# Second layer's scan and first layer's decaying attention: a changed order of four engines' work in a one-core vision tower

## The chip, the cores and the metric

The kernel runs on one core of one Trainium2 chip. The metric is device time in microseconds (us) of one execution. The core has TensorE (matmuls, "PE" in rows; "PEld" is its loading of weights), VectorE ("DVE"), ScalarE ("ACT"), GpSimd ("POOL") and SyncE ("SP"), which issues transfers. Each runs its own instructions in order and waits on semaphores for the others.

## The reference

A vision tower on 64 images of 36 tokens with 192 features, float32: patches, then four layers of a mixing step and a feed-forward step, with residuals. The change touches the mixing step of two layers.

Layer 0, decaying attention: for every image, q and k are elu+1 features of 64 columns; a forget gate gives f = log(1 + exp(-(xWf + b))), summed over the tokens and clipped to +-20; q is scaled by exp(-sum) and k by exp(+sum); scores q k are masked to be causal; the output is (scores v) / (row sum of scores + 1e-6).

Layer 1, a state scan: for each of 192 channels and 16 states, h[t] = a[t] h[t-1] + b[t] with a = exp(rate x delta) and b = delta x B[t]; y = h x C[t]; out = y Wout + bout, where y has 3072 columns; it is added to the residual.

## The kernel before

The program is a list of stages, each a block in which the five engines run their own streams; a barrier stands between stages, and SyncE prefetches the next stage's weights at the start of each (`load`). Tokens lie along the free axis, features on the partitions: 2304 tokens in GROUPS = 8 groups of N = 288 (8 images). A residual tile is 96 partitions x 2 halves.

**`decay_attention_block` (L527).** Two buffers j = 0, 1, each with four PSUM banks. A loop over four pairs of groups (L559 on TensorE, L600 on ScalarE, L630 on VectorE) does every step for both groups before the next step: TensorE forms products (q, k and gate, L565) and values (L571) of both groups, then scores of both (L579), then for both the sum of scores over ones (L587) and the weighted sums (L591). ScalarE takes Exp of the gate (L605), Exp of the negative part (L608), copies the values (L611), then Ln (L617) and the Exp of the clipped sum (L622). VectorE has min (L634), add (L638), elu (L642), scan (L648), clip (L651), scaling of q and k (L657, L659), mask (L664), and at the end add 1e-6 (L670), reciprocal (L673) and two products (L676) that write the output. Semaphores such as `qk`, `masked`, `sums`, `out` hand a group on; `out` frees PSUM for the products of the same buffer. GpSimd copies the input of a group (L553).

**`scan_block` (L1322).** 24 state chunks of 128 channels are worked in PAIRS = 12 pairs per group. For a pair p, TensorE spreads B (`spread_b`, L1358, AHEAD = 3 pairs ahead) and C (`spread_c`, L1366) over the partitions, ScalarE copies B out of PSUM (L1437) and takes Exp for a (L1453), GpSimd multiplies b (L1481), VectorE runs two scans (L1527) and the product with C (L1517) of the pair before. `out` (L1370) multiplies y of a pair by Wout: 128 output features accumulate in bank 6; the other 64 in bank 7, one half of the partitions for each chunk of the pair. So after 12 pairs the 192 outputs lie in three pieces of partitions that don't fit the residual's 96 x 2. ScalarE copies both banks (`accumulated`, L1424), TensorE moves rows with the identity and a selection matrix (`turn`, L1384, L1386) into the same banks, ScalarE copies them with the bias (`move`, L1431), GpSimd adds them to the residual (`add`, L1473). The order by hand in `group` on TensorE: the last pair's `out` of a group is issued at p == 0 of the next group, `turn` at p == 1, and at p == 2 TensorE waits for `moved` and issues the outputs of pairs 0 and 1. ScalarE's `accumulated` stands at p == 2, `move` at p == 3, each ahead of the Exps; GpSimd's `add` at p == 5.

Of the kernel before, what the change touches and what calls it, by code (L numbers as in the profile page):

```python
# [29 lines left out]
P = 96  # L30
# [496 lines left out]
def decay_attention_block(nc, m, w, load, x, dst):  # L527
# [13 lines left out]
    r4 = lambda a, k: a.rearrange("p (a b) -> p a b", a=k)  # L541
    with nc.Block() as block:
# [12 lines left out]
        @block.tensor  # L555
        def _(pe):
            pe.sem_inc(S["values"], 2)
            pe.wait_ge(m.loaded, m.due)
            with pe.Fori(0, GROUPS // 2) as i:  # L559
                for j in range(2):  # L560
                    g = 2 * i + j
                    pe.wait_ge(S["out"], g + 1)
                    for q, wt in enumerate((w["Wqk"], w["Wff"])):
                        for c in range(2):
                            last = nc.tensor.matmul(ps(j, q)[:, 0:N], wt[:, c, :], x[:, c, span(g, N)],  # L565
                                                    start=c == 0, stop=c == 1)
                    last.then_inc(S["products"], 1)
                    pe.wait_ge(S["copied"], g + 1)
                    for p in range(4):
                        for c in range(2):  # L570
                            last = nc.tensor.matmul(ps(j, 2 + p // 2)[0:PAIR, (p % 2) * D:(p % 2) * D + D],  # L571
                                                    s[f"x{j}"][:, c, p * PAIR:p * PAIR + PAIR], w["Wv"][:, c, :],
                                                    start=c == 0, stop=c == 1)
                    last.then_inc(S["values"], 1)
                for j in range(2):
                    g = 2 * i + j
                    pe.wait_ge(S["qk"], g + 1)
                    for p in range(4):
                        last = nc.tensor.matmul(ps(j, 0)[0:PAIR, p * PAIR:p * PAIR + PAIR],  # L579
                                                s[f"k{j}"][:, p * PAIR:p * PAIR + PAIR],  # L580
                                                s[f"q{j}"][:, p * PAIR:p * PAIR + PAIR], start=True, stop=True)
                    last.then_inc(S["scores"], 1)
                for j in range(2):
                    g = 2 * i + j
                    pe.wait_ge(S["masked"], g + 1)
                    pe.wait_ge(S["v_copied"], g + 1)
                    nc.tensor.matmul(ps(j, 3)[0:P, 0:N], m.ones[0:PAIR, 0:P],  # L587
                                     s[f"score{j}"].rearrange("p a b -> p (a b)"), start=True, stop=True)
                    for c in range(2):
                        for p in range(4):  # L590
                            last = nc.tensor.matmul(ps(j, 1 + c)[0:P, p * PAIR:p * PAIR + PAIR],  # L591
                                                    s[f"v{j}"][:, p, c * P:c * P + P], s[f"score{j}"][:, p, :],
                                                    start=True, stop=True)
                    last.then_inc(S["sums"], 1)

        @block.scalar
        def _(act):
            nc.scalar.preload_act_table_set(LOG_EXP)
            act.wait_ge(S["negb"], 1)
            with act.Fori(0, GROUPS // 2) as i:  # L600
                for j in range(2):
                    g = 2 * i + j
                    act.wait_ge(S["products"], g + 1)

                    nc.scalar.activation(s[f"forget{j}"], ps(j, 1)[:, 0:N], ACT.Exp, bias=s["negb"],  # L605
                                         scale=-1.0).then_inc(S["e"], 1)
                    act.wait_ge(S["min"], g + 1)
                    nc.scalar.activation(s[f"neg{j}"], s[f"neg{j}"], ACT.Exp).then_inc(S["exp"], 1)  # L608
                    act.wait_ge(S["values"], g + 3)
                    for q in range(2):  # L610
                        last = nc.scalar.activation(s[f"v{j}"][:, 2 * q:2 * q + 2, :],  # L611
                                                    r4(ps(j, 2 + q)[0:PAIR, 0:2 * D], 2), ACT.Copy)
                    last.then_inc(S["v_copied"], 1)
                for j in range(2):
                    g = 2 * i + j
                    act.wait_ge(S["u"], g + 1)
                    nc.scalar.activation(s[f"forget{j}"], s[f"forget{j}"], ACT.Ln).then_inc(S["log"], 1)  # L617
                for j in range(2):
                    g = 2 * i + j
                    act.wait_ge(S["clip"], g + 1)  # L620

                    nc.scalar.activation(s[f"cum{j}"], s[f"cum{j}"], ACT.Exp,  # L622
                                         scale=w["sign"]).then_inc(S["decay"], 1)
# [698 lines left out]
def scan_block(nc, m, w, load, delta, coef, rates):  # L1322
# [15 lines left out]
    with nc.Block() as block:  # L1338
        @block.sync
        def _(sp):  # L1340
            load(sp)
# [2411 lines left out]
```

## Time and profile before

| | us |
|---|---|
| three runs | 2727.55, 2731.86, 2739.22 |
| median | 2731.86 |
| profiled execution | 2728.09 |
| its span, first to last instruction | 2726.3 |
| mean granted clock of TensorE | 0.887 of 2.4 GHz |
| TensorE busy | 2216.0 (81%) |
| VectorE, ScalarE, GpSimd busy | 1295.8, 1074.7, 944.8 |
| decaying attention, first matmul to last division | 84.3 to 190.8 |
| scan, first matmul to last addition | 612.8 to 859.9 |

The span leaves 1.8 us of the execution's own time outside. A share of busy time over the span says little, as each stage has another limit; what counts is who waits for whom in the stage. In timeline rows an entry like [4.26 <-DVE scratch L659] is the idle time of that engine ahead of the instruction and what ended it. The granted clock is 1.0 at 2.4 GHz and 0.5 at 1.2 GHz.

### The profile page before, as it was taken

How to read it: one execution, taken by the hardware profiler on the slowest of the kernel's cores; microseconds unless marked ns; L12 is line 12 of the kernel's file. 1: busy time of each engine (PE TensorE's matmuls, PEld its weight loads, DVE VectorE, ACT ScalarE, POOL GpSimd, SP SyncE). 2: the span in 40 equal slices, each digit the busy share in tenths (PEclk: the TensorE clock that was granted, in tenths of full speed). 3: DMA queues.
4: the chain of work that ended last, by engine and by line, in shares of the span. 5: the costliest groups of instructions: out<-in, count | busy, mean ns of one | idle time of the engine just before them, and what ended most of it. 6: DMA issues, size and time to landing. Idle time of an engine off the chain costs nothing. (4 is left out here: it accounts for less than half of the span.)

```text
span 2726.3 us, 39098 instructions
## 1 busy us (share of the span) xinstructions
PE 2216.0 (81%) x10708; PEld 1468.3 (54%) x10708; DVE 1295.8 (48%) x2165; ACT 1074.7 (39%) x2327; POOL 944.8 (35%) x826
## 2 busy tenths in 40 slices
PE   7886897979998789897857777762999969993995
PEld 5663554434554557444423333341878747883884
DVE  2555612047886223216679999941111126773111
ACT  0325314256665222425666666541323224220332
POOL 0000301005662100000068888823434331554665
PEclk9778858978999889998879999965999979996997
DMA  4001201010000310100000000002555541001675
GB/s 139 19 16 34 63 1 58 13 49 1 0 0 1 96 51 0 36 4 10 5 1 0 0 0 0 0 26 68 177 159 170 149 110 45 9 10 37 173 180 139
DMA packets 88723, 139.66 MB, mean 51 GB/s; under 512 B 32749, under 2 KB 67431, under 8 KB 85324
## 3 DMA queue, kind: packets, MB, share of 16 engines
q1 hardware_dynamic: 67688, 121.05, 13.7%
q0 software_dynamic: 20960, 17.72, 4.2%
q8 instruction: 34, 0.56, 0.1%
q14 instruction: 41, 0.34, 0.1%
HBM read 113.07 MB, written 23.89 MB: 50 GB/s over the span
## 5 line engine op out<-in xcount | busy, mean ns | idle before, releaser
L3373 DVE TENSOR_TENSOR scratch<-scratch,psum 128x512 f32<-128x512 f32 (+1 forms) x116 | 73.9, 637 | 483.3 <-ACT scratch L3351 483.3
L2369 POOL TENSOR_TENSOR scratch<-scratch 128x864 f32<-128x864 f32 x128 | 257.5, 2014 | 30.8 <-DVE scratch L2423 27.9
L2423 DVE TENSOR_TENSOR_SCAN scratch<-psum,scratch 128x864 f32<-128x864 f32 x128 | 250.4, 1956 | 22.0 <-POOL scratch L2349 5.1
L1481 POOL TENSOR_TENSOR scratch<-full,scratch 128x576 f32<-128x576 f32 x96 | 134.8, 1405 | 267.2 <-ACT scratch L1437 244.0
L2322 ACT ACTIVATE psum<-full,rates 128x280 f32 (+1 forms) x384 | 170.4, 486 | 113.9 <-DVE scratch L2423 113.9
L3299 PE MATMUL psum<-scratch,full 128*128 128x256 f32 (+1 forms) x928 | 212.3, 372 | 0.0
L2248 PE MATMUL psum<-scratch,identity 128*128 128x512 f32 (+1 forms) x512 | 208.5, 532 | 0.0
L3299 PEld LDWEIGHTS psum<-scratch,full 128*128 128x128 f32 (+1 forms) x928 | 162.0, 188 | 39.2 <-issue 27.6
L3218 POOL DMA_INDIRECT scratch<-rows,scratch x108 | 103.6, 959 | 212.0 <-PE psum L3281 185.3
L3351 ACT ACTIVATE scratch<-psum 128x512 f32<-128x512 f32 (+1 forms) x116 | 64.6, 557 | 245.8 <-PE psum L3303 245.8
L3314 PE MATMUL psum<-full,scratch 128*128 128x192 f32 (+1 forms) x928 | 154.6, 326 | 0.0
L3236 POOL DMA_INDIRECT sums<-scratch x92 | 139.0, 1511 | 42.7 <-issue 20.1
L1527 DVE TENSOR_TENSOR_SCAN scratch<-psum,scratch 128x288 f32<-128x288 f32 x192 | 134.8, 744 | 35.4 <-ACT psum L1453 27.7
L3314 PEld LDWEIGHTS psum<-full,scratch 128*128 128x128 f32 (+1 forms) x928 | 149.7, 180 | 0.0
L2504 POOL DMA_INDIRECT pairs<-full x108 | 107.6, 997 | 113.9 <-DVE full L2721 83.7
L2548 PE MATMUL psum<-full,weights 96*116 (+1 forms) x576 | 127.4, 382 | 0.0
L2248 PEld LDWEIGHTS psum<-scratch,identity 128*128 128x128 f32 x512 | 89.5, 190 | 67.1 <-issue 61.9
L3303 PE MATMUL psum<-scratch,full 64*128 64x256 f32 (+1 forms) x928 | 121.7, 381 | 0.0
L2362 POOL TENSOR_TENSOR scratch<-full 128x864 f32 (+1 forms) x8 | 16.3, 2034 | 295.4 <-DVEq L2387 295.4
L232 PE MATMUL psum<-scratch,mean_weights 96*96 96x288 f32 x352 | 98.7, 438 | 22.4 <-ACT scratch L249 22.4
L2548 PEld LDWEIGHTS psum<-full,weights 96*116 96x116 f32 x576 | 104.8, 182 | 21.3
L2412 DVE TENSOR_TENSOR scratch<-scratch,psum 128x864 f32<-128x864 f32 (+1 forms) x128 | 112.8, 882 | 6.3 <-ACT scratch L2309 6.3
(492 smaller groups left out, 4317.6 us busy)
## 6 DMA issues: line engine op xcount, KB each, us to landing
full<-a_w SPq DMA_DIRECT2D x24, 1152.0 KB, 5.0
full<-f_Wgu SPq DMA_DIRECT2D x22, 696.0 KB, 5.4
full<-a_w SPq DMA_DIRECT2D x24, 576.0 KB
full<-f_W SPq DMA_DIRECT2D x16, 576.0 KB, 4.0
full<-f_Wdown SPq DMA_DIRECT2D x22, 348.0 KB
sums<-zeros SPq DMA_DIRECT2D x24, 288.0 KB
scratch<-patches SPq DMA_DIRECT2D x8, 864.0 KB, 4.6
full<-sums SPq DMA_DIRECT2D x24, 288.0 KB, 5.9
```

The lines of the kernel that those rows point to most:

```text
L1481: nc.gpsimd.tensor_tensor(s[f"b{p % 2}"], delta[:, part(p):part(p) + 1, span(i, N)].broadcast_to([128, 2, N]), s[f"bc{p % AHEAD}"], ALU.mu ...
L1527: nc.vector.tensor_tensor_scan(s[f"h{p % 2}"][:, e, :], a[e], s[f"b{p % 2}"][:, e, :], 0.0, ALU.mult, ALU.add).then_inc(S["scan"], 1)
L2248: last = nc.tensor.matmul(acc[:, lo:hi], m.identity[:], s[f"y{q % YS}"][:, lo:hi], start=False, stop=q == STATES - 1)
L2322: last = nc.scalar.activation(bl(a[q % 2][:, c * N:c * N + N])[:, :, 1:L], bl(dt[:, c, span(i, N)])[:, :, 1:L], ACT.Exp, scale=rates[:, c, ...
L2369: nc.gpsimd.tensor_tensor(s[f"b{q % 2}"], s["dtx"], s[f"bc{q % 2}"].broadcast_to([128, C, N]), ALU.mult).then_inc(S["b"], 1)
L2412: nc.vector.tensor_tensor(by_chunk(s[f"y{q % YS}"])[:, 0:own, :], s[f"h{q % 2}"][:, 0:own, :], m.psum[:, 7:8, 0:N].broadcast_to([128, own, ...
L2423: nc.vector.tensor_tensor_scan(flat(s[f"h{q % 2}"]), a[q % 2], flat(s[f"b{q % 2}"]), 0.0, ALU.mult, ALU.add).then_inc(S["scan"], 1)
L2548: last = nc.tensor.matmul(up(n)[:, b, q * TWO:q * TWO + TWO], each[:, c, k * chunk:k * chunk + chunk], x[:, c, span(i, TWO)], start=c == 0 ...
L3236: nc.gpsimd.indirect_dma_start(out=sums[j], in_=s[f"y{j}"][:, h, :], in_offset=None, compute_op=ALU.add, out_offset=bass.IndirectOffsetOnA ...
L3299: nc.tensor.matmul(out(q, a), wt[:, q, cols(a)], x[:, 0, :], start=a == 0, stop=False)
L3303: last = nc.tensor.matmul(out(q, a), wt[half, 2, cols(a)], x[half, 1, :], start=False, stop=a == 1)
L3314: last = nc.tensor.matmul(m.psum[0:HALF, 6 + j, h * D:h * D + D], s[f"hidden{j}"][:, k, h * HALF:h * HALF + HALF], wb[f"wd{j}"][:, k, :], ...
```

## The change

In the decaying attention the two groups no longer go in lockstep. A helper `staggered` writes the order: a first step, then `both(g, j)` seven times, then a last step. TensorE's `both` forms products of the next group, scores of this one, values of the next, sums of this one. ScalarE runs a whole `step` of the next group, then `inverse` of this one: Ln(sum + 1e-6) and Exp(-that) in place of VectorE's add and reciprocal. VectorE interleaves likewise and ends with `divide`, three products, because the weighted sums now lie in bank 2 except a last quarter of the second half, which lies beside the sum in bank 3. The wait for `out` moves from the products to the values.

In the scan `turn`, `select` and `move` go. ScalarE's `accumulated` evacuates each bank with the bias in one step, at p == 3 behind the Exps. SyncE then issues three transfers from SBUF to SBUF that move the rows to where the residual has them (the second copy of the 64 features into a tile `second`, whose first 32 partitions are zero), and GpSimd adds the three pieces in three additions of 288 columns. A group's last two output pairs are issued at p == 0 and 1 of the next group, none at p == 2, and two at p == 3. The bias is laid out for 128 partitions.

```diff
+    def summed(j, c, p):
+        bank, at = (3, N) if c and p == 3 else (2, c * N + p * PAIR)
+        return ps(j, bank)[0:P, at:at + PAIR]
+    def staggered(engine, first, both, last):
+        first(0, 0)
+        with engine.Fori(0, GROUPS // 2 - 1) as i:
+            both(2 * i, 0)
+            both(2 * i + 1, 1)
+        both(GROUPS - 2, 0)
+        last(GROUPS - 1, 1)
...
+            def products(g, j):
+                for q, wt in enumerate((w["Wqk"], w["Wff"])):
+                    for c in range(2):
+                        last = nc.tensor.matmul(ps(j, q)[:, 0:N], wt[:, c, :], x[:, c, span(g, N)],
+                                                start=c == 0, stop=c == 1)
+                last.then_inc(S["products"], 1)
+            def values(g, j):
+                pe.wait_ge(S["copied"], g + 1)
+                pe.wait_ge(S["out"], g + 1)
+                for p in range(4):
+                    for c in range(2):
+                        last = nc.tensor.matmul(ps(j, 2 + p // 2)[0:PAIR, (p % 2) * D:(p % 2) * D + D],
+                                                s[f"x{j}"][:, c, p * PAIR:p * PAIR + PAIR], w["Wv"][:, c, :],
+                                                start=c == 0, stop=c == 1)
+                last.then_inc(S["values"], 1)
+            def scores(g, j):
+                pe.wait_ge(S["qk"], g + 1)
+                for p in range(4):
+                    last = nc.tensor.matmul(ps(j, 0)[0:PAIR, p * PAIR:p * PAIR + PAIR],
+                                            s[f"k{j}"][:, p * PAIR:p * PAIR + PAIR],
+                                            s[f"q{j}"][:, p * PAIR:p * PAIR + PAIR], start=True, stop=True)
+                last.then_inc(S["scores"], 1)
+            def sums(g, j):
+                pe.wait_ge(S["masked"], g + 1)
+                pe.wait_ge(S["v_copied"], g + 1)
+                nc.tensor.matmul(ps(j, 3)[0:P, 0:N], m.ones[0:PAIR, 0:P],
+                                 s[f"score{j}"].rearrange("p a b -> p (a b)"), start=True, stop=True)
+                for c in range(2):
                     for p in range(4):
+                        last = nc.tensor.matmul(summed(j, c, p), s[f"v{j}"][:, p, c * P:c * P + P],
+                                                s[f"score{j}"][:, p, :], start=True, stop=True)
+                last.then_inc(S["sums"], 1)
+            def first(g, j):
+                products(g, j)
+                values(g, j)
+            def both(g, j):
+                products(g + 1, 1 - j)
+                scores(g, j)
+                values(g + 1, 1 - j)
+                sums(g, j)
+            def last(g, j):
+                scores(g, j)
+                sums(g, j)
+            staggered(pe, first, both, last)
...
+            def step(g, j):
+                act.wait_ge(S["products"], g + 1)
+                nc.scalar.activation(s[f"forget{j}"], ps(j, 1)[:, 0:N], ACT.Exp, bias=s["negb"],
+                                     scale=-1.0).then_inc(S["e"], 1)
+                act.wait_ge(S["min"], g + 1)
+                nc.scalar.activation(s[f"neg{j}"], s[f"neg{j}"], ACT.Exp).then_inc(S["exp"], 1)
+                act.wait_ge(S["u"], g + 1)
+                nc.scalar.activation(s[f"forget{j}"], s[f"forget{j}"], ACT.Ln).then_inc(S["log"], 1)
+                act.wait_ge(S["clip"], g + 1)
+                nc.scalar.activation(s[f"cum{j}"], s[f"cum{j}"], ACT.Exp, scale=w["sign"]).then_inc(S["decay"], 1)
+                act.wait_ge(S["values"], g + 3)
+                for q in range(2):
+                    last = nc.scalar.activation(s[f"v{j}"][:, 2 * q:2 * q + 2, :],
+                                                r4(ps(j, 2 + q)[0:PAIR, 0:2 * D], 2), ACT.Copy)
+                last.then_inc(S["v_copied"], 1)
+            def inverse(g, j):
+                act.wait_ge(S["sums"], g + 1)
+                nc.scalar.activation(s[f"den{j}"], ps(j, 3)[0:P, 0:N], ACT.Ln, bias=m.eps[0:P, 1:2]).then_inc(S["den"], 1)
+                act.wait_ge(S["den"], g + 1)
+                nc.scalar.activation(s[f"den{j}"], s[f"den{j}"], ACT.Exp, scale=-1.0).then_inc(S["recip"], 1)
+            def both(g, j):
+                step(g + 1, 1 - j)
+                inverse(g, j)
+            staggered(act, step, both, inverse)
...
+            def divide(g, j):
+                dve.wait_ge(S["recip"], g + 1)
+                first, rest = 3 * PAIR, g * N + 3 * PAIR
+                nc.vector.tensor_tensor(dst[:, 0, span(g, N)], ps(j, 2)[0:P, 0:N], s[f"den{j}"], ALU.mult)
+                nc.vector.tensor_tensor(dst[:, 1, bass.ds(g * N, first)], ps(j, 2)[0:P, N:N + first],
+                                        s[f"den{j}"][:, 0:first], ALU.mult)
+                nc.vector.tensor_tensor(dst[:, 1, bass.ds(rest, PAIR)], ps(j, 3)[0:P, N:N + PAIR],
+                                        s[f"den{j}"][:, first:N], ALU.mult).then_inc(S["out"], 1)
+            def first(g, j):
+                gates(g, j)
+                decays(g, j)
+                scaled(g, j)
+            def both(g, j):
+                gates(g + 1, 1 - j)
+                mask(g, j)
+                decays(g + 1, 1 - j)
+                scaled(g + 1, 1 - j)
+                divide(g, j)
+            def last(g, j):
+                mask(g, j)
+                divide(g, j)
+            staggered(dve, first, both, last)
...
+            with sp.Fori(0, GROUPS) as i:
+                sp.wait_ge(S["acc"], 2 * i + 2)
+                own_wait(sp, S["sp_turn"])
+                sp.dma_start(s["moved"][0:128 - P, :], s["acc"][P:128, 0, :]).then_inc(S["moved"], 16)
+                sp.dma_start(s["moved"][128 - P:P, :], s["acc"][0:D - 128, 1, :]).then_inc(S["moved"], 16)
+                sp.dma_start(s["second"][128 - P:P, :], s["acc"][D - 128:128, 1, :]).then_inc(S["moved"], 16)
+                sp.wait_ge(S["sum"], 3 * i + 4)
+                own_wait(sp, S["sp_turn"])
...
-                    if p == 0 and not first:
-                        out(i - 1, PAIRS - 1)
-                    if p == 1 and not first:
-                        turn(i - 1)
-                    if p == 2 and not first:
-                        pe.wait_ge(S["moved"], 2 * i)
-                    if p == 2:
+                    if p < 2 and not first:
+                        out(i - 1, PAIRS - 2 + p)
+                    if p == 3 and not first:
+                        pe.wait_ge(S["acc"], 2 * i)
+                    if p == 3:
                         out(i, 0)
-                    if p >= 2:
-                        out(i, p - 1)
+                    if p >= 3:
+                        out(i, p - 2)
...
-            def accumulated(g):
+            def accumulated(g, first):
                 act.wait_ge(S["out"], PAIRS * g + PAIRS)
-                nc.scalar.activation(s["acc"], m.psum[:, 6:8, 0:N], ACT.Copy).then_inc(S["acc"], 1)
-            def move(g, first):
-                act.wait_ge(S["turned"], g + 1)
                 if not first:
-                    act.wait_ge(S["sum"], g)
-                for c in range(2):
-                    nc.scalar.activation(s["turned"][:, c, :], m.psum[0:P, 6 + c, 0:N], ACT.Identity,
-                                         bias=w["bout"][:, c:c + 1]).then_inc(S["moved"], 1)
+                    act.wait_ge(S["sum"], 3 * g + 1)
+                for k in range(2):
+                    own_wait(act, S["act_turn"])
+                    nc.scalar.activation(s["acc"][:, k, :], m.psum[:, 6 + k, 0:N], ACT.Identity,
+                                         bias=w["bout"][:, k:k + 1]).then_inc(S["acc"], 1)
...
-                    if p == 2 and not first:
-                        accumulated(i - 1)
-                    if p == 3 and not first:
-                        move(i - 1, second)
                     for e in range(2):
                         act.wait_ge(S["scan"], 2 * at + e + 1)
                         own_wait(act, S["act_turn"])
                         nc.scalar.activation(bl(a[e])[:, :, 1:L], bl(delta[:, part(p), span(i, N)])[:, :, 1:L],
                                              ACT.Exp, scale=rates[:, 2 * p + e:2 * p + e + 1]).then_inc(S["a"], 1)
+                    if p == 3 and not first:
+                        accumulated(i - 1, second)
...
-                pool.wait_ge(S["moved"], 2 * g + 2)
-                own_wait(pool, S["pool_turn"])
-                h = m.h[:, :, span(g, N)]
-                nc.gpsimd.tensor_tensor(h, s["turned"], h, ALU.add).then_inc(S["sum"], 1)
+                pool.wait_ge(S["moved"], 48 * g + 48)
+                for c, part in ((0, s["acc"][0:P, 0, :]), (1, s["moved"]), (1, s["second"])):
+                    pool.wait_ge(S["sum"], 3 * g + (3 if part is s["second"] else 1))
+                    own_wait(pool, S["pool_turn"])
+                    h = m.h[:, c, span(g, N)]
+                    nc.gpsimd.tensor_tensor(h, part, h, ALU.add).then_inc(S["sum"], 1)
```

## Rows read from the trace of the kernel before

**Rows 1.** Windows: each engine's busy time, granted clock, DMA share, GB/s.

```profile
101.70:115.30 13.60, 13.51 (x60) 10.99 (x59) 8.08 (x13) 0.26 (x1) 0.00 (x0) 0.51 0.00 0
...
1040.00:1080.00 40.00, 40.00 (x281) 32.68 (x280) 9.16 (x20) 9.39 (x22) 2.66 (x4) 1.00 0.00 0
```

**Rows 2.** Timeline of the decaying attention, TensorE: start, us, engine, line, tiles, count, idle.

```profile
84.32 4.12 PE L565 MATMUL psum<-full,weights 96*128 x8 [3.55 <-DVEq L627]
...
88.23 4.26 PE L571 MATMUL psum<-weights,scratch 96*72 96x192 f32 x16
...
92.33 2.10 PE L565 MATMUL psum<-full,weights 96*128 x8
...
94.27 2.76 PE L571 MATMUL psum<-weights,scratch 96*72 96x192 f32 x16
...
101.29 2.18 PE L579 MATMUL psum<-scratch 64*72 64x72 f32 x16 [4.26 <-DVE scratch L659]
...
103.40 1.27 PE L587 MATMUL psum<-scratch,ones 72*96 72x288 f32 x2
...
110.80 4.20 PE L565 MATMUL psum<-full,weights 96*128 x8
...
136.06 4.20 PE L565 MATMUL psum<-full,weights 96*128 x8
```

**Rows 3.** The same timeline: the last division, and the next stage's first matmul.

```profile
189.97 0.82 DVE L676 TENSOR_TENSOR full<-psum,scratch 96x288 f32 x2 [0.16 <-DVE scratch L673]
...
191.94 4.63 PE L226 MATMUL psum<-full,mean_weights 96*96 x9 [4.60 <-PEq L60]
```

**Rows 4.** Timeline of the retention stage, TensorE.

```profile
1044.53 1.20 PE L1815 MATMUL psum<-scratch 96*72 96x72 f32 x16
...
1049.21 2.88 PE L1826 MATMUL psum<-scratch 72*96 72x72 f32 x32
```

**Rows 5.** Groups by line: busy us, mean ns, idle before and what ended it.

```profile
L256 ACT ACTIVATE scratch<-psum,eps 96x288 f32<-96x288 f32 x88 | 42.6, 484 | 7.2 <-PE psum L232 6.9
...
L258 ACT ACTIVATE scratch<-scratch 96x288 f32<-96x288 f32 x88 | 39.0, 443 | 2.9
...
L673 DVE RECIPROCAL scratch<-scratch 96x288 f32<-96x288 f32 x8 | 15.6, 1950 | 0.3
```

**Rows 6.** Timeline of the scan around one change of groups, and its end.

```profile
706.89 0.42 PE L1366 MATMUL psum<-coef,scratch 96*128 x2
...
708.00 0.73 DVE L1517 TENSOR_TENSOR scratch<-scratch,psum 128x576 f32<-128x576 f32 x1
...
709.09 0.42 PE L1366 MATMUL psum<-coef,scratch 96*128 x2
...
712.38 0.42 PE L1366 MATMUL psum<-coef,scratch 96*128 x2 [0.78 <-DVE scratch L1517]
...
715.89 1.41 POOL L1473 TENSOR_TENSOR residual<-scratch,residual 96x576 f32 x1
...
716.39 0.42 PE L1366 MATMUL psum<-coef,scratch 96*128 x2
...
720.41 1.40 DVE L1527 TENSOR_TENSOR_SCAN scratch<-psum,scratch 128x288 f32<-128x288 f32 x2 [0.20 <-ACT psum L1453]
...
854.99 0.65 ACT L1424 ACTIVATE scratch<-psum 128x576 f32<-128x576 f32 x1 [6.20 <-PE psum L1377]
...
858.50 1.39 POOL L1473 TENSOR_TENSOR residual<-scratch,residual 96x576 f32<-96x576 f32 x1 [10.72 <-ACT scratch L1431]
```

**Rows 7.** Transfers: issues by line, KB each, us to landing; one row of SyncE's timeline.

```profile
full<-sums SPq DMA_DIRECT2D x24, 288.0 KB, 5.9
...
full<-adapter_logits SPq DMA_DIRECT2D x3, 9.0 KB, 1.7
...
scratch<-score_rows SPq DMA_DIRECT2D x1, 9.0 KB, 2.6
...
453.30 0.59 SPq L210 DMA_DIRECT2D full<-full  x1
```

More of the change, by code:

```diff
@@ L558, in _ @@
             pe.wait_ge(m.loaded, m.due)
[L559 to L563, printed above, removed]
-                        for c in range(2):
[L565 to L568, printed above, removed]
-                    for p in range(4):
[L570 to L594, printed above, removed]
@@ L599, in _ @@
             act.wait_ge(S["negb"], 1)
[L600 to L623, printed above, removed]
@@ new lines, in gates @@
+            def gates(g, j):
+                dve.wait_ge(S["products"], g + 1)
+                nc.vector.tensor_scalar(s[f"neg{j}"], ps(j, 0)[:, 0:N], 0.0, None, ALU.min).then_inc(S["min"], 1)
+                dve.wait_ge(S["e"], g + 1)
+                nc.vector.tensor_scalar(s[f"forget{j}"], s[f"forget{j}"], 1.0, 1e6, ALU.add, ALU.min
+                                        ).then_inc(S["u"], 1)
+                dve.wait_ge(S["exp"], g + 1)
+                nc.vector.scalar_tensor_tensor(out=s[f"elu{j}"], in0=ps(j, 0)[:, 0:N], scalar=0.0,
+                                               in1=s[f"neg{j}"], op0=ALU.max, op1=ALU.add).then_inc(S["elu"], 1)
@@ new lines, in mask @@
+            def mask(g, j):
+                dve.wait_ge(S["scores"], g + 1)
+                nc.vector.tensor_tensor(s[f"score{j}"], r4(ps(j, 0)[0:PAIR, 0:N], 4),
+                                        w["causal"].rearrange("p (a b) -> p a b", a=1)
+                                        .broadcast_to([PAIR, 4, PAIR]), ALU.mult).then_inc(S["masked"], 1)
+            def divide(g, j):
[6 more added lines that the diff above has]
+                                        s[f"den{j}"][:, first:N], ALU.mult).then_inc(S["out"], 1)
@@ L1379, in out @@
                 last.then_inc(S["out"], 1)
-            def turn(g):
-                pe.wait_ge(S["acc"], g + 1)
-                nc.tensor.matmul(m.psum[0:P, 6, 0:N], m.identity[:, 0:P], s["acc"][:, 0, :], start=True, stop=True)
-                for k in range(2):
-                    last = nc.tensor.matmul(m.psum[0:P, 7, 0:N], s["select"][:, k, :], s["acc"][:, k, :],
-                                            start=k == 0, stop=k == 1)
-                last.then_inc(S["turned"], 1)
             def group(i, first, final):
@@ L1413, in _ @@
             group(GROUPS - 1, False, True)
+            out(GROUPS - 1, PAIRS - 2)
             out(GROUPS - 1, PAIRS - 1)
-            turn(GROUPS - 1)
         @block.scalar
@@ L3504, in program @@
               lambda w, load: rates_block(nc, m, w, load, x, m.act(4, 2, 128), coef, rates))
-        stage({"Wout": (128, (24, D), F32, a["a1_Wout"]), "bout": (P, (2,), F32, a["a1_bout"]),
+        stage({"Wout": (128, (24, D), F32, a["a1_Wout"]), "bout": (128, (2,), F32, a["a1_bout"]),
                "pick": (96, (32,), F32, a["c_pick"])},
```

82 lines of the change are left out of this document (22 added, 60 removed).

## The prediction

> **What bounds the kernel now.** I read the slices of the page first, then the windows of the two stages that the diff touches, then their timelines. The program is a row of stages with a barrier between them, so each is judged alone. The first stage, the decaying attention, runs from 84.3 us to the last division at 190.8 [rows 2, 3], 106.5 us; the second, the scan, from 612.8 to 859.9, 247 us. No other stage has an instruction changed.
>
> In the decaying attention TensorE shows busy in long stretches (13.51 of 13.60 us), but at a granted clock of 0.51 [rows 1], so its matmuls take twice as long. Two groups are run in lockstep, and TensorE sits idle 4.3 us while VectorE and ScalarE work out the gates of both (101.29 [rows 2]); right after that gap the clock stands at 1.2 GHz, for 14 of the 25 us of a pair. The repeating piece is 110.80 to 136.06, 25.3 us for two groups.
>
> In the scan TensorE is the bound. Call "slot p" what TensorE does for channel pair p: spread C of p, spread B of p+3, then one output pair. A plain slot is 709.09 - 706.89 = 2.2 us [rows 6]. Two slots of twelve are longer: slot 1, 709.09 to 712.38 (3.29, with the turn and the wait for the evacuation), and slot 2, 712.38 to 716.39 (4.01, two output pairs). 10 x 2.204 + 3.29 + 4.01 = 29.34 us a group.
>
> **Decaying attention, the stagger.** In the new order TensorE does products(g+1), scores(g), values(g+1), sums(g). Work per group at 2.4 GHz: products 94.27 - 92.33 = 1.94 [rows 2]; values 2.7 (from 94.27 on [rows 2]); scores 0.6, half of 16 small matmuls in 1.20 [rows 4]; the sum over ones 0.5 (2 of the records of which the products have 8 in 1.94); weighted sums 1.4, half of 2.88 [rows 4]. Sum 7.1 us; I add 0.1 for wait points: 7.2.
>
> Does anything else take longer? Take the start of products(g+1) as 0. They end at 2.15. By the timeline of [rows 2] VectorE's gates take 1.45 and its mask 0.45: masked at 4.05, while sums(g) begin only at 5.3, so that wait is covered. Log, scan, clip, Exp and scaling end at 6.8, before scores(g+1) at 9.1. The sums end at 7.2. The inverse, which the change moves from VectorE to ScalarE, is Ln 0.48 and Exp 0.44 instead of add 0.45 and reciprocal 1.95 [rows 5]; with 0.2 for its own wait it ends at 8.3. The division is three pieces instead of two; two cost 0.82 [rows 3], the short third about 0.2 more: 1.0, out at 9.4. Queued behind that on VectorE are the gates of g+2 (ready 9.35), and on TensorE values(g+2) wait for it, which could start at 9.7. The slack is 0.3: this is the thinnest cover, and each 0.1 beyond it costs 0.1 per group. ScalarE holds about 3.7 us and VectorE 4.7 per group, both under 7.2. The same table set serves both functions, as before, so no table load is added. What is late next is TensorE itself.
>
> The stage then: first products and values as now, 84.3 to 92.3 at 1.2 GHz; 7 x 7.2 = 50.4; the last group alone 0.6 + 0.5 + 1.9 + 0.2 + 1.1 + 1.1 = 5.4. End at 148.1 instead of 190.8: **-42.7**. This needs full clock once warm. The evidence is the retention stage, with the same mixture of wide matmuls and 72-column ones and no gap: clock 1.00 and PE busy 40.00 of 40.00 us [rows 1]. I take no gain for the norm stage behind; its first matmul now starts 1.1 us after the division [rows 3], at half clock; if the clock stayed up it would gain up to 2.5.
>
> The Trainium skill ("TensorE: Matmul & The Clock Gate", section "A second HAM failure mode: psum-queue depth-cycling") speaks against it: short idles between groups of matmuls that cycle PSUM banks can make the clock oscillate. By that rule the stage would land at the mixed case below, about -22; by the retention row it doesn't.
>
> **Scan.** Removed per group: the turn on TensorE (6 matmul records, about 1.5 us) and its wait for ScalarE (about 0.5), i.e. slot 1 goes from 3.29 to 2.2: -1.09. The slot with two output pairs is now slot 3 (4.01, unchanged) and slot 2 has none, 0.5 us of work. Slot 3 can't begin before VectorE's product of pair 2. In a plain slot the product starts 1.1 after the slot and takes 0.73 (708.00 against 706.89 [rows 6]), so slot 2 lasts 1.9 instead of 2.2: -0.3. Together **-1.4** per group, bounds 0 (TensorE keeps waiting) and -2.9 (no idle at all).
>
> ScalarE's evacuation is now two operations of about 0.49 behind the Exps of pair 3 instead of one of 0.65 ahead of them. It begins at 0.1 after slot 2 starts and ends at 1.1. Behind it waits the copy of pair 5, 0.35 us late; the Exp has that much slack before its scan, so I take 0 (bounds 0 to 0.35).
>
> The new wait is on GpSimd. SP waits for the evacuation (1.1), then issues three transfers, each 0.6 long on its queue (as L210, also SBUF to SBUF [rows 7]): third issue starts at 2.5. The trace has no landing for this kind; the nearest rows are 1.7 (9 KB to SBUF) and 2.6 us; the far one 5.9 for 288 KB [rows 7]. I take 2.0: small and undisturbed, as no other traffic runs here. Landed at 4.5 after slot 2 starts. Queued on GpSimd behind that wait are the three additions (2.4: 0.8 each, since half of the 1.39 for twice the width is 0.7 (858.50 [rows 6]) and a part is fixed) and then b of pair 6 (1.4), ready at 8.4. Now the addition starts 3.5 after slot 2 (715.89 - 712.38) and pair 6's scan 8.0 after it (720.41) [rows 6]; in the new order slots 2 and 3 take 0.3 less, so the scan is wanted at 7.7. It comes 0.7 late; the product behind it has 0.4 slack (2.2 - 1.1 - 0.7) before the next slot waits for it. Cost **+0.3** per group, bounds 0 (landing up to 1.6) and +4 (landing 5.9). SP's queue has nothing else in it until the next stage.
>
> Per transition -1.1, seven of them: -7.7. The start saves the four setup operations: -0.4. The end costs: two output pairs behind the last slot instead of one, +1.7; after it evacuation, transfers and additions 1.0 + 0.2 + 1.3 + 2.0 + 2.4 = 6.9 instead of 4.9 (854.99 to 859.9, the addition being 1.4 [rows 6]): +2.0. Scan: -7.7 - 0.4 + 3.7 = **-4.4**.
>
> **Sum.** -42.7 - 4.4 = -47.1 against the profiled execution's 2728.1: 2681.0. The median of the runs shown is 3.8 above that execution; I put the new median 2 above: **2683**.
>
> **Rivals.**
> A, the clock oscillates in the decaying attention. For: it does so now. Against: it falls only behind the 4.3 us gap [rows 1, 2]. Half of the groups at half clock: a group there is 3.9 + 4.0 + 1.1 + 3.7 = 12.7 us (84.32 to 88.23 to 92.33; 2.18 / 2; 103.40 to 110.80 halved [rows 2]), the mean 10, so 7 x 2.8 = 20 us back: 2703.
> B, half clock throughout, that is, the overlap is had but the matmuls stay slow: 7 x 12.7 + 92.3 + 7 = 188: only -2.8 there, 2724, no measurable change.
> C, the transfers land late, 3.9 instead of 2.0 (halfway to the 5.9 of the large ones [rows 7]): 7 x 1.9 + 1.9 = 15 us back: 2698.
> D, the other side: GpSimd's wait behind the transfers takes over the scan. Each us of landing beyond 2 costs 8 us (seven groups and the end); all 47 us are gone at 2.0 + 5.9 = 7.9 us, and at 10 us the kernel is at 2747. Against: even the 288 KB row is at 5.9, the small ones at 1.7 and 2.6 [rows 7].
> E, the stagger doesn't overlap: the inverse's wait on ScalarE holds the next gates, and a group takes its whole chain, some 10 us, at full clock: 2703 as in A.
>
> **Chances.** Forecast 0.73; C 0.09; A and E together 0.08; B 0.07; D 0.03. The forecast's own range: down to 2670 (period 7.0, landing 1.7, the norm stage's 2.5, TensorE's scan idle gone), up to 2692 (period 8.0: +5.6; evacuation +0.35 a group). With C the range is 2670 to 2701. A measurement of this kernel tells about 0.5%, 13.7 us, from no change: faster (under 2718) 0.90, same 0.07 (B), slower 0.03 (D).
>
> **What would show each step.** Right: in the profile after, TensorE without a gap over 1 us between 84 and 145 us, clock 1.0 from about 91 us on; first norm matmul behind the division at 149 instead of 191.9; reciprocal gone, ScalarE Ln/Exp at 0.48/0.44; evacuations in the scan 27.9 to 28.3 us apart, with slots 2.2, 1.9, 4.0 (slots 1 to 3); transfers landing about 2 us after issue; GpSimd's addition at 4.5 after slot 2 starts. Wrong: clock 0.5 windows between 95 and 145; VectorE idle before the divisions with TensorE waiting for "out"; the scan of pair 6 waiting for GpSimd by more than 1 us; slot 2 as long as 2.2.

## The result and the profile after

The changed kernel takes **2695.1 us** at the median of 4 executions (2689.2 to 2696.2), the kernel before 2732.3; ratio 0.9855, 95% interval 0.9833 to 0.9878. The profiled execution takes 2689.2 (span 2687.4), against 2681.0 in the sum. The forecast was 2683, with a range of 2670 to 2701. The median lies in that range, but 12 above the forecast and outside the forecast's own part of the range, which ended at 2692: only rival C, transfers that land late, had carried it to 2701, and seven of the eight sets of transfers landed in time. So the hit owes something to luck. One of the two halves came out with the wrong sign.

Between the first matmuls of stages, which the timelines of TensorE show, the time moved as follows (profiled executions, us; "decay alone" and "scan alone" hold one half of the change each, "one pair a slot" is the better version below):

| | before | changed | changed, again | decay alone (2 traces) | scan alone | one pair a slot (2 traces) |
|---|---|---|---|---|---|---|
| decaying attention | 107.6 | 67.4 | 67.5 | 66.2, 66.2 | 107.2 | 66.2, 67.4 |
| eight stages between | 420.9 | 412.1 | 422.1 | 425.3, 425.4 | 420.3 | 412.2, 412.0 |
| scan | 248.2 | 252.0 | 252.4 | 248.1, 248.1 | 250.6 | 235.3, 235.3 |
| three stages ahead of the mamba scan | 148.4 | 154.4 | 148.5 | 154.1, 154.1 | 148.3 | 154.3, 154.3 |
| all else, to the end of the span | 1801.2 | 1801.5 | 1799.3 | 1799.0, 1799.2 | 1800.8 | 1799.3, 1798.1 |

The decaying attention gave 40.2 (forecast 42.7), the scan lost 3.8 (forecast: gained 4.4). The rest, -2.5 together, is in stages that the diff doesn't touch. These rows show where the changed kernel's scan begins and where the stage behind it does:

```profile
561.96 0.64 PE L1416 MATMUL psum<-coef,scratch 96*128 96x288 bf16 x2 [10.34 <-DVE scratch L1544]
...
813.94 6.48 PE L226 MATMUL psum<-residual,mean_weights 96*96 x16 [8.47 <-PEq L60]
```

**Decaying attention.** Windows of the changed kernel; columns as in [rows 1].

```profile
95.00:142.00 47.00, 46.31 (x329) 38.55 (x327) 29.01 (x69) 24.20 (x53) 4.10 (x5) 1.00 0.00 1
142.00:157.00 15.00, 10.96 (x34) 7.58 (x35) 4.08 (x10) 3.74 (x6) 0.00 (x0) 0.54 0.20 69
```

Its timeline: one group, then the last two.

```profile
104.34 2.15 PE L578 MATMUL psum<-full,weights 96*128 x8
...
105.07 0.44 ACT L655 ACTIVATE scratch<-scratch 96x288 f32<-96x288 f32 x1
105.67 0.45 DVE L707 TENSOR_TENSOR full<-psum,scratch 96x288 f32 x1 [1.68 <-ACT scratch L655]
...
106.33 0.22 DVE L710 TENSOR_TENSOR full<-psum,scratch 96x72 f32 x1
...
106.42 0.73 PE L595 MATMUL psum<-scratch 64*72 64x72 f32 x8
...
107.08 2.82 PE L587 MATMUL psum<-weights,scratch 96*72 96x192 f32 x16
...
111.57 2.15 PE L578 MATMUL psum<-full,weights 96*128 x8
...
140.58 0.73 PE L595 MATMUL psum<-scratch 64*72 64x72 f32 x8
142.50 0.44 DVE L700 TENSOR_TENSOR scratch<-psum,weights 72x288 f32<-72x288 f32 x1
142.99 1.27 PE L603 MATMUL psum<-scratch,ones 72*96 72x288 f32 x2 [1.68 <-DVE scratch L700]
144.06 2.73 PE L607 MATMUL psum<-scratch 72*96 72x72 f32 x16
148.50 0.22 DVE L710 TENSOR_TENSOR full<-psum,scratch 96x72 f32<-96x72 f32 x1
149.83 7.43 PE L226 MATMUL psum<-full,mean_weights 96*96 x16 [3.04 <-PEq L60]
```

Where the windows of before showed a clock of 0.51 over matmuls that filled 13.51 of 13.60 us [rows 1], the whole of 95 to 142 us is now at 1.00. A group takes 111.57 - 104.34 = 7.23 us against 25.3 for two. The division ends and frees the output at 106.55, 2.2 after the products start; TensorE gets to the values, which need it, only at 107.08. So the thin cover holds, by 0.5. Only the last group is off: its mask (142.50) stands behind the division of the group before on VectorE, TensorE is idle 1.68, and the weighted sums run at half clock, 1.2 GHz (2.73 us; 1.50 in the groups before).

**Scan.** Timeline of the changed kernel from slot 2 of a group (its evacuation starts at 689.14):

```profile
688.86 0.42 PE L1424 MATMUL psum<-coef,scratch 96*128 x2
...
690.79 0.42 PE L1424 MATMUL psum<-coef,scratch 96*128 x2 [1.27 <-DVE scratch L1557]
...
691.40 0.59 SPq L1398 DMA_DIRECT2D scratch<-scratch  x1
...
693.76 1.55 POOL L1518 TENSOR_TENSOR residual<-scratch,residual 96x288 f32 x2 [1.54 <-DMA scratch<-scratch]
...
694.80 0.42 PE L1424 MATMUL psum<-coef,scratch 96*128 x2
...
695.58 0.79 POOL L1518 TENSOR_TENSOR residual<-scratch,residual 96x288 f32 x1 [0.27 <-POOL residual L1518]
...
696.34 2.77 POOL L1526 TENSOR_TENSOR scratch<-full,scratch 128x576 f32<-128x576 f32 x2
...
697.01 0.42 PE L1424 MATMUL psum<-coef,scratch 96*128 x2
...
697.86 1.40 DVE L1567 TENSOR_TENSOR_SCAN scratch<-psum,scratch 128x288 f32<-128x288 f32 x2 [1.69 <-POOL scratch L1526]
...
699.97 0.42 PE L1424 MATMUL psum<-coef,scratch 96*128 x2 [0.69 <-DVE scratch L1557]
...
702.22 0.42 PE L1424 MATMUL psum<-coef,scratch 96*128 x2
...
704.47 0.42 PE L1424 MATMUL psum<-coef,scratch 96*128 x2
```

Slots 2 and 3 last 1.93 and 4.01, as forecast. Then GpSimd waits 1.54 for the transfers, pair 6's scan waits 1.69 for GpSimd (697.86), and the slot from 697.01 lasts 2.96. The later slots of the group last 2.25, where [rows 6] had 2.20. Evacuations are 29.0 apart (29.34 before, 28.3 at most in the forecast). A scan of pair 6 that waits more than 1 us for GpSimd was one of the signs of being wrong that the prediction named. The landing itself is as assumed:

```profile
scratch<-scratch SPq DMA_DIRECT2D x16, 72.0 KB, 2.0
```

### The profile page after: what moved, and what is told of

The parts are those of the page before. It is cut to its first block and busy times, and to the rows that moved or that the text cites. A ratio compares the mean times of both kernels' runs of the same rounds, so it can differ in the third digit from the quotient of the medians.

```text
span 2687.4 us, 39148 instructions
## 1 busy us (share of the span) xinstructions
PE 2181.2 (81%) x10660; PEld 1443.3 (54%) x10660; DVE 1278.2 (48%) x2154; ACT 1080.8 (40%) x2335; POOL 953.5 (35%) x842
## 5 line engine op out<-in xcount | busy, mean ns | idle before, releaser
L1567 DVE TENSOR_TENSOR_SCAN scratch<-psum,scratch 128x288 f32<-128x288 f32 x192 | 134.8, 743 | 31.1 <-POOL scratch L1526 11.0
L2544 POOL DMA_INDIRECT pairs<-full x108 | 107.6, 997 | 114.1 <-DVE full L2761 83.9
L2288 PEld LDWEIGHTS psum<-scratch,identity 128*128 128x128 f32 x512 | 89.6, 191 | 67.4 <-issue 62.0
```

The lines of the kernel that those rows point to most:

```text
L1567: nc.vector.tensor_tensor_scan(s[f"h{p % 2}"][:, e, :], a[e], s[f"b{p % 2}"][:, e, :], 0.0, ALU.mult, ALU.add).then_inc(S["scan"], 1)
L2288: last = nc.tensor.matmul(acc[:, lo:hi], m.identity[:], s[f"y{q % YS}"][:, lo:hi], start=False, stop=q == STATES - 1)
```

## Experiments

**The two halves alone.** Each kernel holds one half of the diff.

> The decaying attention of the changed kernel with the scan of the kernel before. Theory (the whole gain is the decaying attention's, the scan part costs a little): the stage takes 42 us less, nothing else moves: 2732.3 - 42 = 2690, so about 4 us under the whole change (2695.1), and evacuations in the scan 29.34 apart. Rival (the scan part does gain its 4.4, and the 10 us missing from the forecast are lost by other stages): 2695.1 + 4.4 = 2699.5.

> The scan of the changed kernel with the decaying attention of the kernel before. Theory: 2732.3 + 3.6 = 2736, evacuations 29.0 apart, the scan's matmuls to its last GpSimd addition 250.7 us instead of 247.1. Rival (the 3.6 is an accident of one execution, with its one stretch at half clock; the part gains as forecast): 2732.3 - 4.4 = 2728.

Scan alone: median 2731.5 against 2727.8, ratio 1.0018 (1.0004 to 1.0032), evacuations 29.04 apart. Its scan takes 2.4 more than before in the table (3.6 expected). That is no gain but a small loss, as the theory has it. Decaying attention alone: median 2696.0 against the same 2727.8, 31.8 less; ratio 0.988 (0.9866 to 0.9895). That is the rival's difference (32.8) and not the theory's (42), but it doesn't come from the rival's cause: the stage is 41.4 shorter, the scan is as before (248.1), and what is lost lies elsewhere, as the eight stages between take 425 and the three ahead of the mamba scan 154. Run again with that question:

> The decaying attention alone a second time. Its first trace has the decaying attention 41.4 us shorter than before and the scan as before, but the span only 33.6 shorter: norm to rates 424 us where other traces have 412, and the three stages ahead of the mamba scan 154 where others have 148. Theory (which of these an execution gets is no property of the kernel): over more executions it also falls below 2690, the median 2684 to 2692. Rival (the scan of the kernel before keeps the later stages in their longer form, so the new scan has an indirect gain that hides its own loss): all executions at 2694 to 2698 again, with 424 and 154 in the trace.

Median 2695.8 against 2730.8, ratio 0.9853 (0.9828 to 0.9878), the same stage times in the trace, yet 2 of 6 executions at 2682.0 and 2686.5, of which there is no trace. The median is the rival's, the two short executions the theory's. So it stays open whether the rest of the program prefers its longer form with this kernel. The halves don't add up to the whole either: +3.7 with -31.8 or -35.0 is -28 or -31, and the whole change is at -37.2. That the new scan has an indirect gain would fit this, but isn't shown.

**What repeats.** The changed kernel a second time:

> The changed kernel itself a second time, with a trace of its own, to see which of its stages repeat. Theory (what the unedited stages between the decaying attention and the scan and behind the scan gain or lose, -8 and +9 us, is where half clock happens to fall in one execution and is no effect of the change): these stages differ by several us from the first trace, while the decaying attention (period 7.23) and the scan (29.0) repeat within 0.1 per group. Rival (they are a consequence of the change): they repeat within 1 us. Time about 2695 by both.

Median 2691.4. Period 7.23 and evacuations 29.04 apart repeat; the eight stages between take 422.1, not 412.1, and the three later ones 148.5, not 154.4. So these stages move by 10 and 6 us between executions of one kernel, here in opposite directions. They also move one without the other: the kernel with the later landing (below) has 412.1 with 148.5. What decides between the two forms isn't shown.

**Is it GpSimd's wait?** Two ways to take pair 6 out of it. First the three additions are moved as they are:

```diff
-                    if p == 5 and not first:
+                    if p == 8 and not first:
                         add(i - 1)
```

> The changed kernel with GpSimd's three additions of a group after pair 8's product instead of after pair 5's: it no longer stands waiting for the transfers while VectorE wants b of pair 6. Theory (the wait in GpSimd's queue is what keeps a group at 29.0): the 2.0 us idle of TensorE ahead of the 12-pair group's pair 7 goes, down to what the additions themselves take from pair 9 on (3.9 us beside 0.8 us of room per pair): evacuations 28.0 to 28.4 apart, 2695.1 - 7 x 0.8 = 2689.5. Rival (VectorE's chain of two scans and a product, 2.245 a pair, bounds the group and takes up whatever is freed): 29.0 apart, 2695.

Then they are taken apart:

```diff
+            AT = (5, 7, 9)
...
-            def add(g):
-                pool.wait_ge(S["moved"], 48 * g + 48)
-                for c, part in ((0, s["acc"][0:P, 0, :]), (1, s["moved"]), (1, s["second"])):
+            def add(g, k):
+                c, part = ((0, s["acc"][0:P, 0, :]), (1, s["moved"]), (1, s["second"]))[k]
+                if k == 0:
+                    pool.wait_ge(S["acc"], 2 * g + 2)
+                else:
+                    pool.wait_ge(S["moved"], 48 * g + 48)
...
-                    if p == 5 and not first:
-                        add(i - 1)
+                    if p in AT and not first:
+                        add(i - 1, AT.index(p))
```

> The changed kernel with the three additions one by one: the one that needs no transfer after pair 5's product, waiting only for the evacuation, the others after pairs 7 and 9; at the end of the scan the first of them runs beside the transfers. Theory (the wait in GpSimd's queue): each fits into the 0.8 us of room of a pair, so evacuations 27.9 to 28.2 apart, and 1.5 off the end: 2695.1 - 7 - 1.5 = 2686.5. Rival (VectorE's chain bounds the group): 29.0 apart and 1.5 off the end: 2693.5.

Moved in one piece: 28.8 apart, where 28.0 to 28.4 were expected, ratio 0.9834 (0.9809 to 0.9859). Taken apart: **28.0** apart (the sum's own slots, 10 x 2.204 + 1.93 + 4.01 = 27.98), ratio 0.9807 (0.9793 to 0.9821), median 2680.3, which is 6 under the expected 2686.5. Two evacuations with the additions taken apart:

```profile
642.19 0.89 ACT L1475 ACTIVATE scratch<-psum,weights 128x288 f32<-128x288 f32 x2 [0.32 <-PE psum L1435]
...
670.19 0.89 ACT L1475 ACTIVATE scratch<-psum,weights 128x288 f32<-128x288 f32 x2 [0.33 <-PE psum L1435]
```

The rival, a bound by VectorE at 29.0, falls. With the additions moved in one piece the size was missed: they wait for no transfer, but their 2.5 us in one piece still make a scan wait 1.05. Timeline of that kernel:

```profile
655.28 1.55 POOL L1518 TENSOR_TENSOR residual<-scratch,residual 96x288 f32 x2
...
657.76 2.77 POOL L1526 TENSOR_TENSOR scratch<-full,scratch 128x576 f32<-128x576 f32 x2
...
659.29 1.41 DVE L1567 TENSOR_TENSOR_SCAN scratch<-psum,scratch 128x288 f32<-128x288 f32 x2 [1.05 <-POOL scratch L1526]
```

**Wait or work, and how much per us of landing.** Two doses of the wait, the additions in their old place. The first kernel leaves the three transfers out, so its output lacks the moved rows:

```diff
-                sp.dma_start(s["moved"][0:128 - P, :], s["acc"][P:128, 0, :]).then_inc(S["moved"], 16)
-                sp.dma_start(s["moved"][128 - P:P, :], s["acc"][0:D - 128, 1, :]).then_inc(S["moved"], 16)
-                sp.dma_start(s["second"][128 - P:P, :], s["acc"][D - 128:128, 1, :]).then_inc(S["moved"], 16)
...
-                pool.wait_ge(S["moved"], 48 * g + 48)
+                pool.wait_ge(S["acc"], 2 * g + 2)
```

> The changed kernel without the three transfers: GpSimd's additions stay after pair 5 and wait for the evacuation alone, the moved rows are zeros (so rows 96 to 191 of the second layer's output lack their sum). It prices the wait apart from the additions. Theory: the additions begin as soon as b of pair 5 is done, 3.4 us after slot 2 starts instead of 4.9; b of pair 6 is ready at 7.45, before VectorE wants it at 7.7: evacuations 28.0 apart as with the additions spread, and 3 us off the end: 2693 - 7.3 - 3 = 2683. Rival (the additions' own 2.6 us in one piece are the cost, not the wait): 28.6 or more apart, 2687.

```diff
+                sp.dma_start(s["spare"][128 - P:P, :], s["acc"][0:D - 128, 1, :]).then_inc(S["ahead"], 16)
+                sp.wait_ge(S["ahead"], 16 * i + 16)
                 sp.dma_start(s["moved"][0:128 - P, :], s["acc"][P:128, 0, :]).then_inc(S["moved"], 16)
```

> The changed kernel with one more transfer of a part of acc, to a tile that nobody reads, whose landing SyncE awaits before it issues the three: their data land one issue-to-landing later, 2.0 to 2.3 us by the trace. Theory (GpSimd's wait behind the transfers holds pair 6, and its slack is used up): each us of it goes through, evacuations 29.0 + 2.1 = 31.1 to 31.4 apart, seven groups and the end: 8 x 2.1 to 2.4 = 17 to 19 us, 2693 + 18 = 2711. Rival (part of the wait is hidden by work that TensorE and VectorE still have ahead): under 30.2 apart, under 2702. A third: the longer idle of TensorE in every group brings half clock with it, over 32 apart and over 2718.

Without the transfers evacuations are 27.98 apart and the scan takes 238.4:

```profile
656.84 0.89 ACT L1472 ACTIVATE scratch<-psum,weights 128x288 f32<-128x288 f32 x2 [0.33 <-PE psum L1432]
...
684.83 0.89 ACT L1472 ACTIVATE scratch<-psum,weights 128x288 f32<-128x288 f32 x2 [0.33 <-PE psum L1432]
```

So behind pair 5, around the slot where VectorE is idle 0.8, the additions cost nothing; the wait does. (The whole is at 2692.8, not 2683. Its data differ, and the last expert stage takes 206.7 instead of 191.1, so only its scan can be read.) With the later landing they are 31.1 and 31.0 apart in two gaps, 2.0 more for one landing more. In four gaps with half clock in them they are 32.3 to 32.6 apart. The median is 2709.0 for 2711 expected. So the theory's price holds, and the third case, half clock, comes on top in most groups. A group of that kernel, and one behind it, as windows:

```profile
634.40:665.40 31.00, 26.95 (x145) 14.24 (x144) 24.23 (x37) 18.50 (x38) 19.01 (x16) 1.00 0.03 9
665.50:697.80 32.30, 28.31 (x146) 14.94 (x145) 25.05 (x37) 18.41 (x38) 19.07 (x16) 0.95 0.03 8
```

**A better version.** What is left in a group is TensorE's idle time of 1.3 in slot 2. On top of the additions taken apart:

```diff
-                    if p == 3 and not first:
+                    if p == 2 and not first:
                         pe.wait_ge(S["acc"], 2 * i)
-                    if p == 3:
-                        out(i, 0)
-                    if p >= 3:
+                    if p >= 2:
                         out(i, p - 2)
```

> Builds on the kernel with the additions spread: TensorE now takes one output pair in every slot. The wait for the evacuation and output pair 0 stand in slot 2, where TensorE was idle 1.29 us, and no slot has two. Theory (once GpSimd's wait is gone TensorE bounds a group, 28.0 us, so work moved into its idle time is gained until VectorE's 12 x 2.245 = 26.9 us ends it): slot 2 takes 3.0, the other eleven 2.2, evacuations 27.2 apart: 7 x 0.8 = 5.6 off, 2680.3 - 5.6 = 2674.7. Rival (VectorE's chain already bounds a group, since it needs spread C in slot 3 0.95 us later now): 28.0 apart, 2680.

> The kernel with one output pair in every slot a second time. Its profile had the scan 6.4 us shorter than with the additions spread alone, but the two medians are alike (2681.4 and 2680.3). Theory (its scan repeats at 27.27 a group, and the unedited stages between, 9 to 12 us apart in the traces so far, decide which of two clusters, 2669 and 2682, an execution falls in): scan 235 us again within 1, time between 2669 and 2682. Rival (in the other executions the scan itself is longer, half clock falling into it): the scan in this trace is 238 or more whenever the time is near 2682.

TensorE's timeline there, slots 2 and 3:

```profile
628.19 0.42 PE L1424 MATMUL psum<-coef,scratch 96*128 x2
628.45 0.41 PE L1416 MATMUL psum<-coef,scratch 96*128 x2
629.41 1.24 PE L1432 MATMUL psum<-scratch,weights 128*128 128x288 f32 x4 [0.56 <-ACT scratch L1473]
630.58 0.71 PE L1435 MATMUL psum<-scratch,weights 128*64 128x288 f32 x4
631.22 0.42 PE L1424 MATMUL psum<-coef,scratch 96*128 x2
...
633.42 0.42 PE L1424 MATMUL psum<-coef,scratch 96*128 x2
```

Slot 2 takes 3.0, the next 2.2, evacuations are 27.27 apart and the scan takes 235.3 in both traces. Medians 2681.4 (ratio 0.9823, 0.9809 to 0.9836) and 2671.5 (ratio 0.9789, 0.9771 to 0.9808); over the 12 executions of both, 2664.5 to 2683.3, it is 2674. It beats both kernels. That it beats the additions taken apart alone (2680.3) is shown by the traces of the scan, 6.4 us, and not by the times: the first median lies 1 above, the second 9 below. Both traces are of executions at 2669; what is longer in those near 2682, and so the rival of the second run, stays open.

**What holds the decaying attention up.** The inverse goes back to VectorE, and the stagger stays:

> The changed kernel with the inverse of the decaying attention back on VectorE (add and reciprocal in front of the division), the stagger kept. Theory (the division's end sets TensorE's values two groups on, slack 0.5 us in the trace): sums end, 0.45 + 0.1 + 1.95 + 1.04, so the output is free 1.7 us later than now, 1.2 beyond the slack: period 8.4 instead of 7.23, at full clock, 7 x 1.2 + 1.5 at the end = 10 us more, 2705. Rival (TensorE's idle of 1.2 us per group brings the half clock back, as the 4.3 us did in the kernel before): period 10 or more, 20 us more, 2715. Third: the cover is wider than the trace tells, 7.2 and 2697.

```profile
106.96 1.95 DVE L697 RECIPROCAL scratch<-scratch 96x288 f32<-96x288 f32 x1
...
110.09 2.79 PE L587 MATMUL psum<-weights,scratch 96*72 96x192 f32 x16 [1.01 <-DVE full L703]
```

TensorE now waits 1.01 for the division. The period is 8.28 (8.4 expected), the stage takes 75.4, and the clock is 1.00 from 95 to 140 us; median 2700.5, ratio 0.9892. The changed kernel's stage took 67.4 or 66.2, by how long it starts at half clock, so moving the inverse is worth 8 to 9 of the stage's 40 us, and 1 us of idle per group didn't bring half clock.

Then TensorE gets less to do: this kernel leaves out half of the matmuls of products and values.

> The changed kernel with half of the matmuls of the decaying attention's products and values left out (only the first half of the channels is contracted), so TensorE has 2.5 us less per group to do. Theory (TensorE's 7.1 us of work is the period now; VectorE's gates to scaling, 4.7, and its division, 1.0, come next): period 5.8 to 6.2 at full clock, the stage some 10 us shorter, 2685. Rival 1 (a chain of waits sets the 7.2 and TensorE only fills it): period 7.2. Rival 2 (TensorE's new idle time brings half clock): period 7 or more with the granted clock well under 1 between 95 and 140 us.

Its windows, ahead of and behind the fall of the clock at 116 us:

```profile
95.00:113.00 18.00, 15.44 (x114) 11.78 (x112) 13.23 (x33) 9.46 (x24) 3.00 (x3) 1.00 0.00 0
...
118.00:150.00 32.00, 27.78 (x119) 21.78 (x119) 11.72 (x31) 11.19 (x23) 0.00 (x0) 0.50 0.05 20
```

First come periods of 5.9 and 6.2 at full clock (products at 93.56, 99.42, 105.63, 111.84): TensorE's work was the bound at 7.2, as the theory says. Then come 37 us at half clock and a period of 9.4 (119.64 to 129.06): rival 2. With a third less matmul work the stage gains only 3 to 4 us, 63.5 for 66.2 or 67.4. (Its output data differ, and the expert stages with them, so its median isn't comparable.)

## Why the prediction was right, and where not

- **Period 7.2 at full clock:** 7.23, at 1.00. Rivals A, B and E fall. Removing TensorE's work shortens the period, so it was the bound, as the sum said.
- **Cover of the division, 0.3:** 0.5. With the inverse back on VectorE it is gone, which costs 8 to 9 us.
- **The last group, "5.4":** mis-sized. From the last but one group's sums (140.5) to the last division (148.7) it takes 8.2. The sum left out that the mask stands behind a division on VectorE, and that behind the 1.68 us gap the sums run at half clock. These 2.8 more are what is missing from -42.7. No gain in the norm stage: right, its first matmuls run at half clock.
- **The Trainium skill's rule** ("TensorE: Matmul & The Clock Gate", section "A second HAM failure mode: psum-queue depth-cycling"): in the changed kernel, with 46.31 of 47.00 us busy, the trace doesn't agree, as the clock stays at 1.00. With half of the products and values left out and the same cycling of banks it agrees in part: the clock falls in mid-stage, but once, and stays down.
- **Slots 1 to 3 of the scan:** 2.2, 1.9, 4.0 all measured, and 28.0 a group with the additions taken apart or the transfers left out.
- **"Cost +0.3 per group":** the step that failed. It measured 29.04 - 28.0 = 1.04. The last transfer lands 4.6 after slot 2 starts (691.40 + 2.0) for 4.5 forecast, but the additions start 0.3 behind it, at 4.9; they take 2.6 instead of 2.4, and the hand-over to VectorE 0.1. So pair 6's scan starts 9.0 after slot 2 (697.86 - 688.86). It is wanted at 7.7, so it is 1.3 late instead of 0.7; less 0.5 of slack that leaves 0.76 more over slots 3 to 5 (9.18 against 8.42 with the additions taken apart). The remaining 0.3 had no term: once late, VectorE's own pace of 2.25 a pair, above TensorE's 2.20, sets the six slots up to the end of the group, 6 x 0.045. Over seven groups the step misses 7 x 0.74 = 5.2 of the scan's 8.2.
- **The end, +3.7:** evacuation to last addition takes 812.6 - 805.6 = 7.0 for 6.9 forecast. What came on top is in the transitions: one of 29.8 with half clock in it, 0.8 more, and the seventh, 1.7 more, where GpSimd waited 3.24 for the transfers instead of 1.54 and the whole of that went through (29.57 against 27.91 in the scan alone). With the 5.2 that is 7.7 of the 8.2. Rival D's price, each us of landing costs one per group, is confirmed by the later landing (2.0 for 2.0).
- **"No other traffic runs here":** wrong for the seventh set of transfers. Of the five traces with the changed scan as it is, three (changed, changed again, reciprocal back) have its third transfer land after 3.5 to 3.7 us instead of 2.0. In each of these a packet of the queue that loads instructions runs between issue and landing; in the changed kernel it takes 2.7% of 16 engines' 3.73 us, or 1.6 us of one DMA engine. In the other two (scan alone, half products) no such packet lies there, and the transfer lands after 2.1. The lateness (1.7, 1.5, 1.5) is about the packet's length (1.6, 1.4, 1.4). With the additions moved or taken apart such a packet runs there too, and the transfer lands after 3.2 and 2.9. That the packet is the cause is read from this agreement, not tested.

Rows of the changed kernel for that seventh landing, and of its DMA queues from issue to landing (778.33 to 782.06):

```profile
778.33 0.59 SPq L1398 DMA_DIRECT2D scratch<-scratch  x1
...
782.40 1.55 POOL L1518 TENSOR_TENSOR residual<-scratch,residual 96x288 f32 x2 [3.24 <-DMA scratch<-scratch]
```

```profile
q8 instruction: 1, 0.02, 2.7%
scratch<-scratch SPq DMA_DIRECT2D x1, 72.0 KB, 3.7
```

- **The sum, 2681.0, against the profiled 2689.2:** the scan missed 8.2 and the decaying attention 2.5, and the 2.5 that unedited stages happened to gain cancelled the latter. That is luck.
- **The median, 2 above the sum:** it is 6 above the profiled execution. What the unedited stages add scatters by some 10 us, more than the whole scan part; the sum had no term for that.

## What to carry to other kernels

A wait placed in the queue of an engine that feeds the recurrence costs by what stands behind it. A delay that has used up its slack is not made good when the second engine of the loop is slower than the first: compare their paces (here 2.25 and 2.20) before calling a delay covered. Split work that hangs on a transfer into pieces that fit into the room of one step, and let each wait for no more than it reads. Judge an edit of a few us by its own stage in the trace, since unedited stages can move by more (here by 10 and 6 us). And ask of a range which of its rivals holds it up: here the time fell into a part that only a rival had opened, and that rival didn't happen as priced.

## What the runs showed of the hardware

- **Where half clock fell.** With TensorE idle 1.01 us in each 8.28 (reciprocal back) the clock stayed at 1.00; with 15.44 of 18.00 us busy (half products) 37 us at half clock followed. In the scan the granted clock fell in mid-stage in four of five traces with GpSimd's wait (changed, changed again, scan alone, reciprocal back), in five groups with the later landing, and in none of the traces without the wait. In the changed kernel:

```profile
630.28:659.32 29.04, 27.06 (x147) 14.29 (x145) 24.70 (x37) 18.48 (x39) 19.12 (x16) 1.00 0.03 7
659.32:689.14 29.82, 28.30 (x147) 14.97 (x145) 24.94 (x37) 18.25 (x39) 19.18 (x16) 0.94 0.02 6
```

- **Small SBUF transfers take 2.0 us** from issue to landing (72 KB each; 1.9 for 36 KB), on a queue with nothing else, and 3.5 to 3.7 where a packet that loads instructions fell in between. The Trainium skill ("DMA: Bandwidth & Descriptors", section "Anatomy of one DMA — SWDGE (gpsimd) path") is on transfers that GpSimd issues; it puts their fixed cost at about 2 us, most of it for the confirmation of the write. The transfers here were SyncE's; their 2.0 is of that size, and no run splits it into its parts.
